# A paged-attention residual block: nine block addresses per register load, a shorter VectorE front, and the mixing tables multiplied behind the last pair of x1

### What does this kernel compute?

```python
x = x + L0(x)      # x @ W_base.T plus a rank-16 adapter chosen per request
x = x + L1(x)      # per request a 32x32 matrix over the tokens: w[subjects]
x = x + L2(x)      # the same with another table
# L3, per request:
q, k, v = x @ Wq.T, x @ Wk.T, x @ Wv.T      # 8 query heads, 4 key heads, of 32
q, k = rope(rms(q), pos), rope(rms(k), pos)  # pos = kv_len + t
k_blocks = k_blocks.at[blk, :, off, :].set(k)   # blk = block_tables[pos // 16]
v_blocks = v_blocks.at[blk, :, off, :].set(v)   # two requests may share a block
k_all, v_all = k_blocks[block_tables], v_blocks[block_tables]
scores = q . k_all * SCALE, allowed where pos - 128 < kpos <= pos
x = x + (softmax(scores) . v_all) @ Wo.T
```

### What was edited?

SyncE: for each request that it loads, nine block addresses come to registers by one load from a small tile `starts`, which a second matmul fills; before, each had its own load. It loads ten requests instead of eight, two ahead of the stores and eight behind them, with the first two result stores among them. The stores of new rows go in five parts instead of four, the last two of one tile.

```diff
-EARLY = 24
+X3_ON_ACT = 2
+K_PARTS = (slice(0, 2), slice(2, 4), slice(4, 6), slice(6, 7), slice(7, 8))
+EARLY = 22
+FETCHED_AHEAD = 2
+RESULT_BEHIND = (28, 30)
...
+            sp.wait_ge(s_x, 16)
             sp.dma_start(low_sb[:, LOW_A:], low[:, LOW_A:]).then_inc(s_lowB, 16)
...
+            sp.dma_start(sel_ints[:], sel).then_inc(s_sel, 16)
...
             def blocks(b):
 
+                sp.load(regs, starts[0:1, b - EARLY, 0:BACK + 1])
+                rows = [sp.snap(reg, min_val=0, max_val=CACHE_ROWS - BLOCK) for reg in regs]
                 for j in range(BACK):
-                    r = BLOCK - 1 if j == 0 else 0
-                    row = base_row(regs[j], hist_idx[BLOCK * j + r:BLOCK * j + r + 1, b:b + 1], r)
                     sp.dma_start(hist[BLOCK * j:BLOCK * j + BLOCK, b, :],
-                                 cache[bass.DynSlice(row, BLOCK), :]).then_inc(s_hist[b], 16)
-                row = base_row(regs[BACK], current[0:1, b - EARLY:b - EARLY + 1])
+                                 cache[bass.DynSlice(rows[j], BLOCK), :]).then_inc(s_hist[b], 16)
...
-            for b in range(EARLY, EARLY + 3):
+            for b in range(EARLY, EARLY + FETCHED_AHEAD):
                 blocks(b)
-            for j in range(TILES // 2):
-                store(j)
-            for b in range(EARLY + 3, B):
+            for part in range(len(K_PARTS)):
+                store(part)
...
+            for b in range(EARLY + FETCHED_AHEAD, B):
+                blocks(b)
+                if b in RESULT_BEHIND:
+                    result(RESULT_BEHIND.index(b))
```

```diff
             base(2)
             low_rank(2)
-            tables()
             base(3)
             low_rank(3)
+            tables()
...
-                nc.tensor.matmul(x3_ps[i % 2], M_sb[:, i, :], x1[:, i, :], start=True, stop=True).then_inc(p_x3, 1)
+            def x3_in(i):
...
+                for c in range(C):
+                    last = nc.tensor.transpose(x3_ps[i % 2][:, P * c:P * c + P], x3T[:, i, c, :], cv("ident"))
+                last.then_inc(p_x3, 1)
...
             queries_in(0)
+            x3_in(0)
+            x3_in(1)
             new_keys_in(0)
+            x3_in(2)
             step_in(-2)
+            x3_in(3)
...
+                if n + 4 < TILES:
+                    x3_in(n + 4)
```

```diff
+            act.wait_ge(v_shift, 2)
+            for i in range(TILES):
+                nc.scalar.activation(bad[:, i, BLOCK:WINDOW], cv("ring")[:, BLOCK:], ACT.Relu, scale=-1.0,
+                                     bias=still_bad[:, i:i + 1]).then_inc(a_bad, 1)
...
-                if k == 2:
+                if k == 3:
                     act.wait_ge(p_M, 1)
                     act.wait_ge(z_M, 1)
                     for j in range(BT):
                         rows = slice(T * j, T * j + T)
                         nc.scalar.copy(M_sb[rows, :, T * j:T * j + T], M_ps[rows, :, :]).then_inc(a_M, 1)
+                if k == 1:
                     nc.scalar.activation(unread[:], eps[:], ACT.Sqrt)
```

```diff
+            nc.vector.tensor_tensor(look_back[:], free(cv("ident"), (0, 2), (1, P)), free(looked[:, 0:2], (1, 2), (0, P)),
+                                    ALU.mult).then_inc(v_look, 1)
...
-            link(nc.vector.tensor_reduce(best[:], rows_best[:], AX_X, ALU.max))
+            for half in (B // 2, B // 4):
+                link(nc.vector.tensor_tensor(rows_best[:, :, :, 0:half], rows_best[:, :, :, 0:half],
+                                             rows_best[:, :, :, half:2 * half], ALU.max))
+            link(nc.vector.tensor_reduce(best[:], rows_best[:, :, :, 0:B // 4], AX_X, ALU.max))
...
-            for j in range(TILES // 2):
-                k_sums(j)
-                rotate(1, G, j).then_inc(v_k, 1)
+            for part, tiles in enumerate(K_PARTS):
+                dve.wait_ge(a_kv, tiles.stop)
+                rotate(1, G, tiles, part + 1, (0,))
+                dve.wait_ge(a_ksq, tiles.stop)
+                square_sums(tiles, G, HH * G).then_inc(v_ksum, 1)
+                rotate(1, G, tiles, part + 1, (1, 2, 3)).then_inc(v_k, 1)
...
             q_sums(1)
-            rotate(0, HH * G, 1, range(3))
             q_sums(2)
-            rotate(0, HH * G, 1, (3,)).then_inc(v_q, 1)
...
+                if n + 4 < TILES:
+                    x3_out(n + 4)
                 j, at = n // 8 + 1, n % 8
-                if 2 <= j < TILES // 2 and at < 4:
-                    last = rotate(0, HH * G, j, (at,))
+                if j < TILES // 2 and at < 4:
+                    last = rotate(0, HH * G, slice(2 * j, 2 * j + 2), j + 1, (at,))
```

More of the change, by code:

```diff
@@ L58 @@
 KEYS = WINDOW + T
+ENDS = BLOCK + T
 STEP_W = HH * WINDOW + WINDOW
@@ L75 @@
 _at = 0
-for _name, _n in (("ident", P), ("slot", SLOTS), ("target", 3), ("t", 1), ("inv", HALF), ("same", P),
+for _name, _n in (("ident", P), ("slot", SLOTS), ("target", 3), ("t", 1), ("inv", HALF),
                   ("adapter", 1), ("order", RUNS * B), ("in_block", 2 * BLOCK),
-                  ("ring", KEYS), ("masked", BT), ("group", P), ("t_eye", T), ("behind", 1),
+                  ("ring", WINDOW), ("ends", ENDS), ("group", P), ("t_eye", T), ("behind", 1),
                   ("q_scale", HD), ("k_scale", HD), ("scaling", 1)):
@@ L86 @@
 INTS = {"lens_col": (0, NCOL), "lens_rb": (NCOL, 1), "w1_idx": (NCOL + 1, 1), "w2_idx": (NCOL + 2, 1),
-        "adapter_idx": (NCOL + 3, B), "table": (NCOL + 3 + B, SLOTS)}
-INTS_W = NCOL + 3 + B + SLOTS
+        "adapter_idx": (NCOL + 3, B // 2), "table": (NCOL + 3 + B // 2, SLOTS)}
+INTS_W = NCOL + 3 + B // 2 + SLOTS
 LOW = {"Wt": (0, D), "AT": (C * D, ER), "Bo": (C * (D + ER), ER), "WpT": (C * (D + 2 * ER), D)}
@@ L113, in constants @@
     put("in_block", np.arange(2 * BLOCK)[None] % BLOCK - BIAS)
-    put("ring", np.concatenate([np.arange(WINDOW), np.arange(T)])[None])
-    put("masked", np.where(p[:, None] // T == np.arange(BT)[None], MASKED, 0.0))
+    put("ring", np.arange(WINDOW)[None])
+    put("ends", np.concatenate([np.arange(BLOCK), np.arange(T)])[None])
     put("group", p[:, None] // HD == p[None] // HD)
@@ L119, in constants, with selections @@
     return c
+def selections():
+    p, m = np.arange(P)[:, None, None], np.arange(P)[None, None]
+    j = np.arange(BT)[None, :, None]
+    rows = np.where((p % T == m % T) & (p // T == j), np.float32(MASKED), np.float32(0.0)).astype(np.float32)
+    return (rows.view(np.uint32) >> 16).astype(np.uint16).reshape(P, BT * P).view(np.int32)
 def free(ap, *dims):
@@ L153, in cond_resid_kernel @@
         Wo_sb = sb("Wo_sb", [P, HH, D])
-        sel_sb = sb("sel_sb", [P, BT, P], BF16)
+        sel_ints = sb("sel_ints", [P, BT * P // 2], I32)
+        sel_sb = sel_ints[:].bitcast(BF16).rearrange("p (j m) -> p j m", j=BT)
         bad = sb("bad", [P, TILES, KEYS], BF16)
         spare = sb("spare", [P, TILES * KEYS])
-        ahead = spare[:].bitcast(I32).rearrange("p (i k) -> p i k", i=TILES)
+        ends = spare[:, 0:TILES * ENDS].rearrange("p (i k) -> p i k", i=TILES)
+        wrapped = spare[:, TILES * ENDS:TILES * (ENDS + 2 * BLOCK)].rearrange("p (m i k) -> p m i k", m=2, k=BLOCK)
         last_bad = sb("last_bad", [P, TILES])
+        still_bad = sb("still_bad", [P, TILES])
         shifted = sb("shifted", [P, TILES])
@@ L195, in cond_resid_kernel @@
         pos = sb("pos", [P, TILES])
-        ang = sb("ang", [P, TILES, 2, HALF])
-        turns = sb("turns", [P, TILES, 2, HALF])
+        ang = sb("ang", [P, TILES, HALF])
+        turns = sb("turns", [P, TILES, HALF])
+        size = sb("size", [P, TILES, HALF])
+        quarter = sb("quarter", [P, 1])
         cossin = sb("cossin", [P, TILES, 2, HALF])
@@ L254, in cond_resid_kernel @@
         s_w1g, s_w2g, s_w1d, s_w2d, s_w1o, s_w2o = map(sem, ("s_w1g", "s_w2g", "s_w1d", "s_w2d", "s_w1o", "s_w2o"))
-        s_new = sem("s_new")
+        s_new, s_sel = sem("s_new"), sem("s_sel")
         s_hist = [sem(f"s_hist{b}") for b in range(B)]
-        s_behind = sem("s_behind")
         s_own = [sem(f"s_own{g}") for g in range(TILES)]
-        s_patch = [sem(f"s_patch{b}") for b in range(B)]
+        s_patch = s_hist[0:EARLY] + [sem(f"s_patch{b}") for b in range(EARLY, B)]
         s_out = [sem(f"s_out{g}") for g in range(2)]
@@ L284, in cond_resid_kernel @@
         z_ps = bank[3]
-        x1_ps = [bank[i][:, 0:D] for i in (4, 5, 6, 7)]
+        x1_ps = [[bank[i][:, 0:D] for i in two] for two in ((4, 5), (6, 7), (2, 3), (4, 5))]
         M_ps = bank[1][:, 0:TILES * T].rearrange("p (i c) -> p i c", c=T)
-        x3T_ps = [bank[3][:, 0:D].rearrange("p (c n) -> p c n", c=C), bank[4][:, 0:D].rearrange("p (c n) -> p c n", c=C)]
-        x3_ps = [bank[3][:, 0:D], bank[4][:, 0:D]]
+        x3T_ps = [bank[i][:, 0:D].rearrange("p (c n) -> p c n", c=C) for i in (3, 2)]
+        x3_ps = [bank[5][:, 0:D], bank[6][:, 0:D]]
         kv_ps = [bank[i][:, 0:2 * KW] for i in (5, 6, 7)]
@@ L329, in _, with store @@
[L329 to L333, removed]
+            def store(part):
```

(83 more changed lines are left out.)

127 lines of the change are left out of this document (64 added, 63 removed).

### Where does the old version spend its time?

One profiled execution on the slowest core, in us unless ns is written; L12 is line 12 of the kernel. 1 busy time (PEld: TensorE's weight loads), 2 busy tenths in 40 slices (PEclk: granted clock), 3 DMA queues, 4 the chain that ended last, 5 costly groups with the idle time before them and its releaser, 6 DMA issues.

```text
span 124.6 us, 3167 instructions
## 1 busy us (share of the span) xinstructions
PE 110.9 (89%) x924; PEld 82.9 (67%) x924; DVE 91.2 (73%) x262; ACT 83.4 (67%) x291; POOL 70.6 (57%) x72
## 2 busy tenths in 40 slices
PE   6999999979999990398799899999999999999971
PEld 3354667769988860276687687778776886877550
DVE  6398999899899994013467889778898786665751
ACT  4008332967888893283989869788697897997520
POOL 8448788877877304878778787787887710000000
PEclk9999999999999999756999999999999999999999
DMA  3997795533443391213121212121402120010102
GB/s 67 417 401 261 216 173 194 135 110 107 126 123 108 97 314 48 59 38 96 37 73 47 62 31 67 33 73 28 129 9 90 30 63 3 0 50 0 42 0 84
DMA packets 11056, 12.58 MB, mean 101 GB/s; under 512 B 5491, under 2 KB 8828, under 8 KB 10912
## 3 DMA queue, kind: packets, MB, share of 16 engines
q0 software_dynamic: 3168, 5.13, 14.8%
q1 hardware_dynamic: 7440, 5.16, 14.2%
q10 hardware_dynamic: 432, 2.11, 4.3%
HBM read 13.55 MB, written 2.49 MB: 129 GB/s over the span
## 4 chain that ended last, share of the span: by engine, by line
PE 47%; SPq 19%; issue 11%; ACT 10%; DMA 7%; DVE 3%; POOL 1%; ACTq 0%; POOLq 0%
PE bank L994 11%; SPq L340 7%; SPq L332 7%; PE bank L833 6%; PE bank L1050 5%; PE bank L992 5%; PE bank L977 4%; PE bank L1033 4%; PE bank L1018 3%; PE bank L1010 2%; PE bank L973 2%; DMA new_rows<-qkv 2%; DMA w_rows<-early 2%; ACT early L486 2%; ACT spare L411 2%
## 5 line engine op out<-in xcount | busy, mean ns | idle before, releaser
L387 POOL DMA_INDIRECT hist<-new_rows,patch_idx x32 | 32.5, 1015 | 9.7 <-issue 9.7
L486 ACT ACTIVATE early<-bank,negmax 128x160 f32<-128x160 f32 x64 | 24.7, 391 | 10.3 <-DVE negmax L748 9.8
L373 POOL DMA_INDIRECT hist<-cache,hist_idx x24 | 25.4, 1057 | 8.3 <-issue 7.0
L748 DVE TENSOR_REDUCE negmax<-bank 128x2 f32<-128x320 f32 x32 | 15.7, 489 | 15.5 <-PE bank L994 13.3
L994 PE MATMUL bank<-early,qbd 128*128 128x160 f32 x128 | 24.3, 315 | 0.0
L994 PEld LDWEIGHTS bank<-early,qbd 128*128 128x128 f32 x128 | 20.9, 205 | 0.7
L476 ACT COPY early<-bank 128x384 f32<-128x384 f32 (+2 forms) x36 | 15.8, 443 | 4.8 <-PE bank L973 4.4
L380 POOL DMA_INDIRECT qkv<-new_rows,patch_idx x8 | 7.7, 957 | 8.8 <-DMA new_rows<-qkv 6.7
L486 ACT ACTIVATION_READ_ACCUMULATOR early<-bank,negmax 128x1 f32 x64 | 12.6, 197 | 0.0
L977 PE MATMUL bank<-cst,early 128*128 128x128 f32 x64 | 12.3, 273 | 0.0
L992 PE MATMUL bank<-bad,sel_sb 128*128 128x320 bf16 x32 | 10.3, 321 | 2.0 <-ACT early L476 1.2
(11 more groups left out here) (150 smaller groups left out, 218.8 us busy)
## 6 DMA issues: line engine op xcount, KB each, us to landing
early<-xT ACTq DMA_DIRECT2D x1, 1024.0 KB, 7.7
hist<-cache SPq DMA_DIRECT2D x64, 16.0 KB, 1.6
new_rows<-qkv SPq DMA_DIRECT2D x4, 256.0 KB, 2.6
out<-junk SPq DMA_DIRECT2D x8, 128.0 KB, 1.7
low_sb<-low SPq DMA_DIRECT2D x2, 320.0 KB, 7.7
cst<-const ACTq DMA_DIRECT2D x1, 526.0 KB, 4.6
Wqkv_sb<-WqkvT ACTq DMA_DIRECT2D x1, 512.0 KB, 3.4
hist<-new_rows,patch_idx POOLq DMA_INDIRECT x32, 2.5
```

What stands on the lines that cost most here:

```text
L373: nc.gpsimd.indirect_dma_start(hist[:, b, :], None, cache, bass.IndirectOffsetOnAxis(ap=hist_idx[:, b:b + 1].bitcast(U32), axis=0)).then_i ...
L387: nc.gpsimd.indirect_dma_start(hist[:, b, :], None, new_rows[0:rows], bass.IndirectOffsetOnAxis(ap=patch_idx[:, b:b + 1].bitcast(U32), axi ...
L486: nc.scalar.activation(Pr[:, n % 8, h, :], S_ps[n % 2][:, h, :], ACT.Exp, bias=negmax[:, n % 4, h:h + 1], accum_out=esum[:, g % 2, HH * j ...
L748: nc.vector.tensor_reduce(negmax[:, n % 4, :], S_ps[n % 2], AX_X, ALU.max, negate=True).then_inc(v_max, 1)
```

### How fast was the old version?

| | before |
|---|---|
| median of three runs | 125.6 us |
| the profiled execution, its own time / its span | 126.35 / 124.6 us |
| TensorE matmul busy | 110.9 us (89%) |
| VectorE busy | 91.2 us (73%) |
| ScalarE busy | 83.4 us (67%) |
| GpSimd busy | 70.6 us (57%) |
| mean granted TensorE clock | 0.973 |

### Did it help?

Change in run time: -3.2%.

The changed kernel took 122.75 us (median of four executions, 121.32 to 123.94), against 125.88 us for the kernel before beside it. The ratio is 0.9681, with a 95% interval of 0.9588 to 0.9774. The profiled execution took 121.32 us, with a span of 119.4 us, 5.2 us under the span before. It had a mean granted TensorE clock of 1.0; the other three had 0.985 or 0.986 and spans of 120.5 to 121.1 us, so the median holds a little more than the trace shows.

A forecast was written before the change was run, and what follows sets the result against it. The prediction took SyncE's queue, not arithmetic, to bound the kernel ahead of the loop. Sum: 125.6 - 5.3 (earlier patches) + 2.0 (extra loop work) - 0.5 (clock) = 121.8 us, range 119.2 to 124.0.

The forecast's parts named there:

- SyncE's queue bounds the start, and 5.3 us come back: Ahead of the loop: with 18 block loads instead of 27 before the stores, patches start near 42.9 instead of 48.17.
- The product of the two per-request tables, moved behind the last pair of x1, makes the keys 1.2 us later: Before the first mix: table products (0.7 us) and M copies (1.53 us) stand in front; last keys at about 39.3.
- The extra work in the loop costs 2.0 us: In the loop: four x3 products on TensorE (1.8 us) and VectorE's rotation of the second query pair, 2.0 us in all.
- The clock at the start of the loop gives 0.5 us: TensorE's 4.36 us idle before the first new keys shrinks, and with it the stretch at clock 0.5 to 0.7: 0.5 us back.
- The way to a slower kernel: eight requests behind the stores hold back patches: In the loop: first steps lose 1.5 us each over four requests, late loads delay patches, all 5.3 us given back: 126.5 us.

### Why the prediction came out

The main cause of the gain is SyncE's queue ahead of the stores of the new key rows. The patches, GpSimd's transfers of new rows that open the loop over the requests, wait for the last of these stores. The kernel before issued 27 block loads ahead of them, so that its last store left at 43.93 us though the keys were ready at 38.85; the kernel after issues 18, done at 31.5 us, and the patches that open the loop start at 42.83 instead of 48.17 us. With three requests ahead of the stores and a load for each address put back into the kernel after, the time is 126.91 us, 0.8% above the kernel before, so the thinner front, the x3 transposes and the moved tables bring no gain while that queue stands in front. Nor are they needed for it: the kernel before, changed only in that SyncE loads two requests ahead of the stores instead of three and sends two results among the later loads, and that GpSimd waits for each late request's own loads, took 120.61 us, where the whole change has 122.75. Whether they add something once the queue is short is not shown: with the tables back between the pairs of x1 the kernel after started its patches 2.2 us before that variant (41.38 against 43.59), and its time was 120.56 us, no lower.

Point by point:

- *SyncE's queue bounds the start, and 5.3 us come back.* Right: 5.34 us at the start of the patches. On the way two terms were off and cancelled, which is luck. The last keys were rotated at 40.35, not 39.3, since two parts of one tile each cost VectorE and ScalarE 1.5 us one behind the other; and the last store, now one tile, landed 1.7 us after them instead of the 2.8 that the sum had.
- *The product of the two per-request tables, moved behind the last pair of x1, makes the keys 1.2 us later.* Right in direction: with it back between the pairs the patches start 1.45 us earlier, and the last maximum 0.9 us. Left out was what the idle time does besides. TensorE stands for 1.69 us in front of the first mix. With the tables between the pairs there is no such gap, all four executions had a mean granted clock of 0.998 or more, and the median is 120.56 us. Of the four executions of the kernel after, three had 0.985 or 0.986 and spans 1.1 to 1.7 us longer than the fourth. That their clock fell at this gap is inferred: only the fourth left a trace, and it stayed at 1.0. With three requests and single address loads put back, and a gap of 1.97 us at the same place, the trace does show it: 0.79 and 0.65 granted right behind the gap, 1.0 being 2.4 GHz and 0.5 being 1.2, and the stretch to the last key products 1.5 us longer, which is the size that is missing. The rival, a clock that fell at the start of the loop, is less likely: in the kernel before with two requests ahead and two results among the loads it fell there (0.60 and 0.83), and the sixth maximum came only 0.1 us later than without.
- *The extra work in the loop costs 2.0 us.* This is the term that was mis-sized. With four x3 tiles and the second query rotation left out, the sixth maximum of VectorE comes 14.86 us after the first patch instead of 15.56, and the last 65.43 instead of 66.13: 0.7 us. The sum charged TensorE's busy time in full, as if TensorE set the pace. In the first steps it does not: in the kernel after it idles 0.78, 0.26 and 1.25 us for patches of the rows read from the cache, which GpSimd issues 1.3 us apart.
- *The clock at the start of the loop gives 0.5 us.* Too high for the same reason. From the first patch to the sixth maximum the kernel before took 15.30 us, with the clock at 0.5 to 0.76 for some 9 us of it. With two requests ahead of the stores instead of three, and no more than that, it kept the clock there and took 15.02; with two results among the loads and GpSimd's waits by request besides, 15.07. That is about 0.3 us, and at the last maximum none of it is left (65.90 us before, 65.94 in the second of the two). So most of the low clock fell, it seems, into time in which TensorE would have waited.
- *The way to a slower kernel: eight requests behind the stores hold back patches.* It did not happen, as GpSimd never stood more than 0.49 us between two transfers of the loop, 0.30 being its usual distance. Its price of 126.5 us does not follow from its own words either, since 5.3 us gained and given back make 125.6. It is real, though: in the kernel after with nine single address loads a request GpSimd waited 4.21 and 6.27 us, VectorE 3.5 us for stores of results in the same queue, the last maximum came 3.5 us later and the time was 127.37 us. So the shared load of nine addresses (747 ns against 272 ns for a single one) is not what brings the start forward, but what makes ten requests on SyncE affordable. With eight requests on it, two results among the loads and GpSimd's waits by request, single loads are enough (120.61 us).

By size: 121.8 us was forecast and 122.75 measured, a gain of 3.1 us by the medians where 3.8 was forecast. The traced span fell by 5.2 us, as the loop took back 0.2 instead of 1.5 us. The traced execution of the kernel after is 1.4 us under its median, and the other three had the lower clock, which was not in the sum. That of the kernel before is 0.5 us over its own. The loop charged too high and the clock left out partly cancelled, so that the total came out nearer than its terms, by luck.

The page "Perfetto Trace Analysis" of the Trainium skill, in its section on what "DMA-bound" means, counts as one of its kinds the case that the issuing engine's sequencer track is solid with DMA slices while that time is the making of descriptors and not the moving of data. The trace of the kernel before agrees in part: from 18 to 42 us the queue was filled with pieces of some 0.8 us for 16 KB each, while the DMA engines were busy for 0.33 to 0.62 of the time; but only 0.32 us of a piece is the transfer's own slice, and 0.27 us is the load of its address.

### What carries over to other kernels?

When one queue carries both prefetches and the one transfer that opens the next stage, count what stands ahead of that transfer, and move or shrink it before touching the engines that feed it. Then follow the same queue to its end: what was moved behind comes out later, first as a wait for a result's store and under it as a wait for all loads where one request's would do, and each shows only when the one above it is gone. A product that fits between two stages of TensorE's work should stay there; behind them it becomes, with the copies that follow it, an idle gap (here 1.69 us), and the gap may cost the clock as well.

### What did the runs show of the hardware?

- A load of nine registers from SBUF took 747 ns on SyncE, and a load of one 272 ns; the first request of nine block loads behind the stores took 5.77 instead of 8.02 us of its queue.
- Gaps of under 2 us on TensorE were followed by a lower granted clock in one trace (1.97 us idle, then 0.79 and 0.65 over 6 us) and not in another (1.69 us, then 1.0). In a third, of the kernel before with two requests ahead and two results among the loads, the clock fell to 0.60 and 0.83 behind gaps of 0.33, 0.46 and 0.71 us. I had looked only at the gap of 4.36 us.
- A clock of 0.5 to 0.76 for some 9 us cost about 0.3 us where GpSimd's patches, 1.3 us apart, set the pace. A clock of 0.79 and 0.65 for 6 us cost 1.5 us where TensorE had work without a pause.
